# First comparison of the ternary weight quantization on GpSimd, and a higher pacing weight for transposes

**Trace summary.** One profiled execution on the slowest core, in us unless ns is written; L12 is line 12 of the kernel. 1 busy time (PEld: TensorE's weight loads), 2 busy tenths in 40 slices (PEclk: granted clock), 3 DMA queues, 4 the chain that ended last, 5 costly groups with the idle time before them and its releaser, 6 DMA issues.

```text
span 2785.1 us, 50152 instructions; the slowest of 8 cores (2754.1 to 2785.1 us)
## 1 busy us (share of the span) xinstructions
PE 2289.8 (82%) x11826; PEld 959.7 (34%) x11826; DVE 1705.0 (61%) x3170; ACT 1317.5 (47%) x2433; POOL 669.1 (24%) x1184
## 2 busy tenths in 40 slices
PE   2596797887788898889888879587989989998868
PEld 1253343342333344233333323122333333333323
DVE  4314575657667666877678877576676767684020
ACT  1021343433445454456554545355657576766432
POOL 3212242531221332122212212012121212121243
PEclk8798898997899899899989989688999999998979
DMA  9948374763643553343256752943425343433232
GB/s 217 159 66 141 108 168 105 150 138 92 151 99 83 122 93 81 107 103 84 69 130 167 175 145 80 209 144 96 120 84 132 92 118 100 116 108 77 91 85 89
DMA packets 279774, 326.85 MB, mean 117 GB/s; under 512 B 88192, under 2 KB 245072, under 8 KB 273360
## 3 DMA queue, kind: packets, MB, share of 16 engines
q1 hardware_dynamic: 155600, 187.40, 26.5%
q10 hardware_dynamic: 110592, 101.20, 14.6%
q0 software_dynamic: 13312, 35.03, 7.7%
HBM read 265.71 MB, written 75.89 MB: 123 GB/s over the span
## 4 chain that ended last, share of the span: by engine, by line
PE 53%; DMA 15%; DVE 11%; issue 9%; ACT 6%; POOL 5%; ACTq 1%; SPq 1%; DVEq 0%; POOLq 0%
PE o_ps L1149 12%; PE s_ps L1056 10%; PE pb L1047 8%; PE m_ps L1071 6%; PE pb L1002 5%; PE pb L1025 4%; PE pb L966 4%; DVE mpart L1431 3%; DMA rb<-d_rd 3%; DMA d_dk<-dbf 2%; DMA d_rd<-drc 2%; PE pb L983 2%; DMA xst<-x_seq 2%; POOL dbf L866 2%; POOL khat L869 2%
## 5 line engine op out<-in xcount | busy, mean ns | idle before, releaser
L1431 DVE TENSOR_REDUCE mpart<-m_ps 128x1 f32<-128x512 f32 (+1 forms) x1536 | 945.4, 652 | 389.1 <-PE m_ps L1071 383.4
L1071 PE MATMUL m_ps<-kring,qb 64*128 64x512 bf16 (+1 forms) x1728 | 560.6, 391 | 192.3 <-DVE mpart L1431 128.0
L1278 ACT ACTIVATE pt<-s_ps 128x512 bf16<-128x512 f32 (+1 forms) x672 | 396.3, 590 | 446.1 <-PE s_ps L1056 422.6
L1056 PE MATMUL s_ps<-qb,dring 64*128 64x512 bf16 (+3 forms) x1920 | 591.8, 368 | 14.7 <-ACT pt L1278 6.4
L1149 PE MATMUL o_ps<-pt,vring 128*65 128x512 bf16 (+3 forms) x1920 | 565.9, 379 | 45.7 <-POOL pt L882 23.0
L1280 ACT ACTIVATE pt<-s_ps 128x512 bf16<-128x512 f32 (+1 forms) x672 | 395.5, 589 | 85.5 <-PE s_ps L1056 82.6
L966 PE MATMUL pb<-xhat,wk_sb 128*128 128x512 bf16 x1056 | 288.8, 397 | 50.4 <-ACT kst L1219 23.0
L913 POOL TENSOR_TENSOR x<-part,x 128x512 f32<-128x512 f32 x128 | 162.8, 1273 | 538.1 <-ACT part L1248 538.1
L1047 PE MATMUL pb<-wf_sb,xnt 128*128 128x512 bf16 x1024 | 272.8, 396 | 21.8 <-ACT xnt L1255 21.8
L1002 PE MATMUL pb<-wv_sb,xhat 128*128 128x512 bf16 (+1 forms) x1344 | 285.4, 346 | 1.0 <-ACT kst L1219 1.0
L1056 PEld LDWEIGHTS s_ps<-qb,dring 64*128 64x128 bf16 x1920 | 138.8, 94 | 403.4 <-issue 382.5
(11 more groups left out here) (95 smaller groups left out, 2012.5 us busy)
## 6 DMA issues: line engine op xcount, KB each, us to landing
xst<-x_seq SPq DMA_DIRECT2D x64, 512.0 KB, 5.8
xst<-wft SPq DMA_DIRECT2D x64, 512.0 KB, 5.6
vring<-d_v ACTq DMA_DIRECT2D x240, 130.0 KB, 2.5
kring<-d_k ACTq DMA_DIRECT2D x240, 128.0 KB, 2.7
dring<-d_dk ACTq DMA_DIRECT2D x240, 128.0 KB, 3.0
x<-x_seq SPq DMA_DIRECT2D x16, 1024.0 KB, 5.6
x<-fbias POOLq DMA_DIRECT2D x16, 1024.0 KB, 9.0
out_own<-x SPq DMA_DIRECT2D x16, 1024.0 KB, 4.2
```

Source lines behind the costliest of these rows:

```text
L1056: return t.matmul(s_ps[:, h, q0:512], dring[64 * h:64 * h + 64, x % ND, 128 * (c % 4):128 * (c % 4) + 128], qb[64 * h:64 * h + 64, a % NQ, ...
L1071: return t.matmul(m_ps[:, h, 0:width], qb[64 * h:64 * h + 64, a % NQ, 128 * s:128 * s + 128], kring[64 * h:64 * h + 64, x % NK, 0:width], ...
L1278: _inc(a_.activation(pt[:, k % NP, 0, q0:512], s_ps[:, 0, q0:512], AF.Exp), aE)
L1431: inst = v.tensor_reduce(mpart[:, 4 * h + s, p:p + 1], m_ps[:, h, 0:plain], AX.X, ALU.max)
```

**Starting point.**

| | before |
|---|---|
| median of 3 runs | 2801.16 us (2796.48 to 2802.49) |
| profiled execution, its own time | 2786.63 us |
| its span on the slowest core | 2785.1 us |
| spans of the 8 cores | 2754.1 to 2785.1 us |
| mean granted TensorE clock | 0.907 to 0.914 |
| TensorE (PE) busy | 2289.8 us, 82% |
| VectorE (DVE) busy | 1705.0 us, 61% |
| ScalarE (ACT) busy | 1317.5 us, 47% |
| GpSimd (POOL) busy | 669.1 us, 24% |

**Task.**

```python
x = x + attn(layernorm(x), W_Q, W_K, W_V, W_O, FK0, PK0, FV0, PV0, FK1, PK1, FV1, PV1)
# ffn:
scale = mean(abs(weight))
w_q = clip(round(weight / (scale + 1e-5)), -1, 1)
x = x + einsum('bsi,oi->bso', layernorm(layernorm(x)), w_q) + bias
```

**Modification.** Three things change. The pacing weight of one transpose goes from 0.25 to 0.75. The first comparison of the quantization, `w < -thr`, goes from VectorE (four of 512 columns a tile) to a new GpSimd event WL (two of 1024 columns a tile), and VectorE's second step waits for it; a tile now takes 6 jobs in place of 8. In the two steps ahead of the masks and in the first six of the masks' eight, a job that has a WL in it is not popped, and the jobs behind it wait with it.

```diff
--- before.py
+++ after.py
@@ -81,7 +81,7 @@
 def unit_costs(u):
     kind = u[0]
     if kind in ("T", "T2"):
-        return [0.25] * 8
+        return [0.75] * 8
     if kind == "C":
         return [1.0] * (14 if u[2] == 0 else 8)
     if kind == "K":
@@ -200,6 +200,7 @@
         self.pops = 2
         self.t2done = -1
         self.staged = False
+        self.masking = False
         self.held = []
         self.build()
 
@@ -228,6 +229,8 @@
     def job(self):
 
         if self.jobs:
+            if self.masking and any(e[0] == "WL" for e in self.jobs[0]):
+                return
             for e in self.jobs.pop(0):
                 self.now(e)
 
@@ -308,8 +311,8 @@
             self.jobs += [[("W1", e, 0), ("X", e + 1, 0)], [("W1", e, 1), ("X", e + 1, 1)], [], [], []]
         else:
             xs = [[("X", e + 1, 0)], [("X", e + 1, 1)]] if e + 1 < len(XUSES) else [[], []]
-            self.jobs += [[("W2", e, 0)], [("W2", e, 1)] + xs[0], [("W2", e, 2)], [("W2", e, 3)] + xs[1] + [("WS", e)]]
-            self.jobs += [[], [], [], []]
+            self.jobs += [[("WL", e, 0)], [], [("W2", e, 0), ("WL", e, 1)], [("W2", e, 1)] + xs[0],
+                          [("W2", e, 2)], [("W2", e, 3)] + xs[1] + [("WS", e)]]
 
     def unit_done(self, n):
         u = UNITS[n]
@@ -459,6 +463,7 @@
                     fdone += 1
                 self.pump()
                 m = c - 8 * (a // NPAIR)
+                self.masking = -2 <= m < 6
                 if m >= 0 and m % 2 == 0:
                     self.add("MK", k)
                 if k >= 2:
@@ -680,7 +685,7 @@
     aO = C("aO"); vR = C("vR"); vC = C("vC")
     sD1 = C("sD1"); sD4 = C("sD4"); sD5 = C("sD5")
     sD7 = [C("sD70"), C("sD71")]
-    vW1 = C("vW1"); vW2 = C("vW2"); sWS = C("sWS"); vZ = C("vZ")
+    vW1 = C("vW1"); vW2 = C("vW2"); gW = C("gW"); sWS = C("sWS"); vZ = C("vZ")
     sXO = [C(f"sXO{i}") for i in range(4)]
     sOS = [C(f"sOS{i}") for i in range(4)]
     sCL = C("sCL")
@@ -881,6 +886,21 @@
                     g.wait_ge(aE.sem, 2 * k + 2)
                     _inc(g.affine_select(view, view, [[0, 2], [1, 128]], ALU.is_ge, 0.0,
                                          base=0, channel_multiplier=-1), gM)
+                elif kind == "WL":
+                    i = XUSES[e[1]][1]
+                    s = x_slot[e[1]]
+                    y = h_use[e[1]]
+                    half = e[2]
+                    lo = 1024 * half
+                    g.wait_ge(xld[s][half].sem, 16 * (x_turn[e[1]] + 1))
+                    if half == 0:
+                        g.wait_ge(evB[UPOS[("Z",)] % 2].sem, UPOS[("Z",)] // 2 + 1)
+                        was, o = XUSES[h_at[y - 4]]
+                        if was == "x":
+                            g.wait_ge(tU.sem, UPOS[("T", o // 4, o % 4, 1)] + 1)
+                        else:
+                            g.wait_ge(sWS.sem, 16 * (o + 1))
+                    _inc(g.tensor_scalar(xh[:, y % 4, lo:lo + 1024], xst[s][:, lo:lo + 1024], nthr[:], None, ALU.is_lt), gW)
                 elif kind == "WO":
                     i = e[1]
                     g.wait_ge(tU.sem, NST1)
@@ -1363,15 +1383,7 @@
                     lo = 512 * e[2]
                     if e[2] % 2 == 0:
                         v.wait_ge(xld[s][e[2] // 2].sem, 16 * (x_turn[e[1]] + 1))
-                    if e[2] == 0:
-                        v.wait_ge(evB[UPOS[("Z",)] % 2].sem, UPOS[("Z",)] // 2 + 1)
-                        was, o = XUSES[h_at[y - 4]]
-                        if was == "x":
-                            v.wait_ge(tU.sem, UPOS[("T", o // 4, o % 4, 1)] + 1)
-                        else:
-                            v.wait_ge(sWS.sem, 16 * (o + 1))
-                    chain(v.tensor_scalar(xh[:, y % 4, lo:lo + 512], xst[s][:, lo:lo + 512], nthr[:], None, ALU.is_lt))
-                    settle()
+                    v.wait_ge(gW.sem, 2 * i + e[2] // 2 + 1)
                     inst = v.scalar_tensor_tensor(xh[:, y % 4, lo:lo + 512], xst[s][:, lo:lo + 512], thr[:],
                                                   xh[:, y % 4, lo:lo + 512], ALU.is_gt, ALU.subtract)
                     if e[2] % 2:
```

**Outcome.** Change in run time: +2.3%.

| | before | after |
|---|---|---|
| median of all 4 executions | 2801.82 us | 2877.55 us |
| the 3 of them that the ratio compares | 2796.48, 2801.16, 2802.49 us | 2838.81, 2877.39, 2877.72 us |
| ratio | | 1.0234, 95% interval 1.0189 to 1.0278 |
| profiled execution, its own time | 2786.63 us | 2877.72 us |
| spans of the 8 cores | 2754.1 to 2785.1 us | 2794.6 to 2876.1 us |

The change made the kernel slower by 2.3%, with an interval of 1.9 to 2.8%.

A forecast was written before the change was run, and what follows sets the result against it. The prediction took VectorE to set the pace where the weight is quantized. From 2801 us it took 13 us of saved TensorE waits and added 1 us for the pacing weight: 2789 us, range 2768 to 2812 us.

The forecast's parts named there:

- VectorE sets the pace in the quantization: Where the weight is quantized, 1415 to 1670 us, VectorE is busy 211 of 255 us and TensorE 204.
- its relief is worth 13 us: 64 first comparisons, 33.0 us busy, leave VectorE; half of TensorE's 26.6 us of waits for row maxima counted as saved.
- GpSimd needs 1.6 us a comparison: Quantization: 32 comparisons of 1024 columns on GpSimd, estimated from a 512-column cast of 808 ns; 52 us in all.
- the comparison costs nothing since GpSimd is idle three quarters of the time: Quantization: GpSimd, busy 56 of 255 us, takes 52 us of comparisons; the sum gives this no term.
- The sum: Whole kernel: 2801 - 13 + 1 = 2789 us, the waits saved and the pacing weight's net loss.
- the paused jobs would keep GpSimd clear of the masks: Quantization: the paused jobs keep GpSimd's comparisons clear of most masks; no separate size given.
- late loads were the strongest way to the other side: Three jobs, not seven, before a tile's comparison: late loads stop GpSimd, VectorE, TensorE; 1 us at each of 16 tiles.
- the pacing weight costs 1 us: Steps with transposes: weight 0.75 moves work only, with about 8% more for TensorE in other steps; 1 us lost, net.
- The reading behind it: Transposes: ten took 0.56 us, five 256-column matmuls weighted 0.5 each 0.55 us, so 0.25 was a transpose's true cost.
- What the step said of the way: Steps with transposes: row maxima and exponentials may bound TensorE, while evacuations of transposes have more time; no separate sizes.

**Why the prediction was wrong.**

The prediction was 2789 us, against 2801 before, so 0.4% faster, with a range up to 2812 us; the change was 2.3% slower (ratio 1.0234, interval 1.0189 to 1.0278), and about 1.4% slower in a second measurement on another chip (2845.5 and 2852.0 us against 2808.8).

**The main cause.** The attention runs as 48 blocks of work, the "activations". More than half of the loss, 39 of the 69 us up to the last of them on the median core, lies in activations 28 to 34, where the weight is quantized. There VectorE's order of work now runs behind GpSimd: a load that is given two or three steps, then a comparison of 2.84 us, then VectorE's second comparison, and only then the reductions of the row maxima for which TensorE waits. With the whole change but the comparison cut to 64 of 1024 columns these activations took 341.7 us in place of 378 to 380; before they took 340.6. With the full comparison and each load issued two jobs earlier they took 353 us on four cores and 362 to 367 on the other four. So the comparison's length on top of late loads is shown as the cause in this span. The higher pacing weight makes both worse there: with the comparison moved and the weight left at 0.25 the activations took 356.5 us. Most of the rest lies where only the pacing weight differs, with 10 us of it in a span in which it did not come again in the second measurement.

**That VectorE sets the pace in the quantization, and that its relief is worth 13 us: right, for a comparison that costs next to nothing elsewhere.** With the weight at 0.25, the first comparison off VectorE and almost free on GpSimd (64 columns), the activations took 328.8 us against 340.6, 12 us less, and the kernel ran at 0.9950 of the time before (0.9934 to 0.9966).

**That GpSimd needs 1.6 us a comparison: wrong.** It was scaled from a cast of 512 columns that took 808 ns in the mean in the trace. The comparison took 2.84 us. Between 64 columns (0.44 us) and 1024 (2.84 us) each column costs 2.5 ns; VectorE did 512 columns in 0.48 us in the median, so the work moved to an engine that needs three times as long for it. The Trainium skill ("GPSIMD Engine Reference", section 4.1, "Engine selection") calls one-input elementwise work on this engine roughly line-rate; this case's trace does not agree, with 2.84 us for 1024 columns on GpSimd against 0.48 us for 512 on VectorE.

**That the comparison costs nothing since GpSimd is idle three quarters of the time: wrong, and the step that failed most.** The sum (2801 - 13 + 1) gave the comparison no price on the path. A share of busy time told how much room GpSimd had, and not who waits for it. VectorE takes its events in order, so 44 to 56 us of waiting for GpSimd in that span held up the reductions behind them, and TensorE's waits for row maxima rose from 31.2 to 70.9 us on the slowest core. With the weight left at 0.25, the comparison's length cost 28 us of the span (356.5 against 328.8), which turned 12 us of gain into 16 of loss. That the paused jobs would keep GpSimd clear of the masks came true: with the whole change TensorE waited 4.1 us for masks in this span, with the weight alone about as long (3.6 us in the median), and 0.3 us before.

**That late loads were the strongest way to the other side: right as a mechanism, too small in size.** Between a load's issue and its comparison the schedule's list of events now has two or three steps in 24 of 30 cases, where it had four to six; a step there took 2.5 us before (24 steps of an activation in 59 us), and a load lands 5.4 us after its issue in the median, up to 15.5, on the slowest core. It was priced at 1 us for each of 16 tiles "beyond the saving", which the sum does not do: 2812 is 2801 - 13 + 16 + 8, and without the 13 us of saving it would be 2825. With the weight at 0.25 and the loads two jobs earlier, the span was 12 us shorter; with the whole change it was 25 us shorter on four cores and 11 to 16 on the others.

**That the pacing weight costs 1 us: wrong.** The reading behind it was sound: ten transposes took 0.56 us, and five matmuls of weight 0.5 took 0.55 us, so 0.25 was the true cost of a transpose. But then 0.75 starves the steps with transposes, and this was booked as nearly nothing. The weight alone cost 0.56% (0.13 to 0.99%), 16 us, with TensorE's waits for row maxima in activations 0 to 11 up from 25 to 41 us on the median core. What the step said of the way was right: with 0.75 on the median core TensorE waited 28 to 30 us in place of 9 for ScalarE's exponentials in activations 35 to 47, and 9 in place of 22 for the evacuation of transposes. In the quantization the weight added 6 us alone, but 22 on top of the moved comparison (378 to 380 against 356.5), and for this the sum had no term. With the higher weight kept out of the last two groups of transposes that span went back to 354 us, so the excess is the weight's, in that place.

**The clock was not in the sum.** In activations 28 to 34 the granted clock, a mean over the levels of 2.4 GHz (1.0) and 1.2 GHz, was 0.92 before and 0.87 after on the slowest cores, and 0.93 with the comparison of 64 columns at weight 0.25. TensorE's busy time for the same matmuls was 286 us before, 290 after and 274 with 64 columns. So of the 39 us some 5 are slower matmuls and 34 are waits; of the 28 us that the comparison's length cost, 18 are waits on the median core. Both runs of the whole change had the most idle time in this span (89 and 87 us, median core) and the lowest clock (0.87 and 0.88). That the clock follows from the waits is not shown: at 60 to 61 us of idle time it was 0.89 with the loads earlier and 0.93 with the short comparison.

**What stays open.** Why fuller steps make GpSimd wait longer for the loads (42 to 49 us on most cores with the weight at 0.25, 54 to 77 with 0.75) was not found: the steps from load to comparison are no fewer. The loads themselves landed later, 6.3 us after their issue in the mean over all cores and at most 16.3, against 5.8 and 11.5; this goes the right way, but why they did is not known. The 6 to 8 us in the last groups of queries, seen only with both parts or with the narrow comparison and the weight, are not explained. The kernel before was traced on the first chip only, and the kernels with one part on another, where the stretch up to activation 0 took 7 to 9 us longer in the traces; so the 6, 12 and 16 us against the kernel before in the quantization compare two chips, while 356.5, 346.4, 344.2 and 328.8 us compare with each other on one. The weight's cost varied by run: runs with the weight alone spread over 2804 to 2832 us, those with the narrow comparison at 0.25 over 2788 to 2791. And the 24 to 25 us that the quantization gave back with the loads earlier, or with the weight lower there, did not show in the time of the slowest core: 2839 and 2844 us, and one run of 2859, against 2846 and 2852.

**What to carry to other kernels.**

Where engines take their work in order and one waits for another, an offload is priced by its latency on the receiver's path, that is the wait for its input plus its own duration there, and not by the room that the receiver has. Taking the cost away while all waits stay (the comparison of 64 columns) shows in one experiment what the relief is worth and what the length costs; a part of such a difference can be the clock. When an offload moves a consumer nearer to its load, count the steps that the load is left with and set them against the landing times, their tail included. A pacing weight that already matches the measured cost of its work is not free to be changed: what is taken from one step can leave an engine idle there.

**What the runs showed of the hardware.**

- GpSimd's comparison of f32 against one value per partition, with bf16 out, took 0.44 us for 64 columns and 2.84 us for 1024 (2.5 ns a column), where its cast of 512 columns took 0.63 to 0.81 us in the mean. These two operations of one input don't cost alike on this engine.
- VectorE's operation that reads two inputs became slower with GpSimd's long comparisons beside it: its second comparison of 512 columns took 801 to 875 ns in the mean of a core with 1024 columns on GpSimd, 763 to 792 with 64, and 759 to 770 where GpSimd had none.
- The longer wait can be in the faster kernel: GpSimd waited 68 to 78 us for loads in the fastest kernel of this study, and 39 to 49 in one that was 28 us slower in the same span and differed only in the comparison's length.
